# Column halves for the product inside a chunk, PSUM operands for softplus, and a copy of the first tables inside SBUF

### What does this kernel compute?

```python
dt = softplus(dt + dt_bias)
A_dt = -exp(A_log) * dt                       # per token and head
x_dt = x * dt[..., None]
A_cumsum = cumsum(A_dt, inside a chunk)
Lmat = exp(segment_sum(A_dt))                 # 128 x 128, lower triangle, per chunk and head
Gm = einsum('bclhn,bcshn->bclsh', C, B)
M = Gm * Lmat
Y_diag = einsum('bclsh,bcshp->bclhp', M, x_dt)  # the product inside a chunk
Y_off = einsum('bclhn,bchpn->bclhp', C, states) * exp(A_cumsum)
y = Y_diag + Y_off + D * x
```

### What does the change do?

There are three parts. The product inside a chunk writes two halves of the PSUM partitions, each with 64 columns of the weights, so twice as many matmuls, each with half the weights and the same 64 columns streamed. In softplus, the operands `t` and `u` move from SBUF to PSUM banks 4, 5 and 2, 3, and two later VectorE operations read the transposed sums and dt from PSUM in place of their SBUF copies. The tables of the first head step are copied inside SBUF, ahead of the store of all tables, in place of being loaded back from DRAM after it.

```diff
--- before.py
+++ after.py
@@ -58,6 +58,7 @@
 PRE = 7
 POOL_UNITS = 2
 UNIT_SLOTS = [0, 1, 3, 4, 6]
+COL_TILES = (slice(0, 64), slice(64, 128))
 
 
 def build(nc, x, w_unit, w_gate, w_out, conv_wb, dt_bias, a_log, d_skip, w_down, out):
@@ -188,6 +189,8 @@
         p_dt = psum[:, 2:4, :].rearrange("p b n -> p (b n)").rearrange("p (c h) -> p c h", c=NCH)
         p_acs = psum[:, 4:6, :].rearrange("p b n -> p (b n)").rearrange("p (c h) -> p c h", c=NCH)
 
+        p_half = psum[:, 2:4, :].rearrange("p b n -> p (b n)").rearrange("p (c l) -> p c l", c=NCH)
+        p_exp = psum[:, 4:6, :].rearrange("p b n -> p (b n)").rearrange("p (c l) -> p c l", c=NCH)
         prod_b = psum[:, 6:8, :].rearrange("p b n -> p (b n)")
 
         def pre_prod(u):
@@ -323,18 +326,22 @@
             for u in range(PRE, PRE + 2):
                 sp.wait_ge(sem["unit_l"], u - 1)
                 load_unit(u, unit_tile(0, 0, u - PRE))
+            sp.dma_start(dskip[0][:, :], d_skip[bass.ds(0, HH)].partition_broadcast(128)).then_inc(sem["tab_in0"], 16)
             sp.wait_ge(sem["dtdec"], 1)
+            sp.dma_start(tabs[0][:, 0:4, :, :].rearrange("p k c h -> p (k c h)"),
+                         tab_stage[:, 0, :, :, :].rearrange("p k c h -> p (k c h)")).then_inc(sem["tab_in0"], 16)
+            sp.wait_ge(sem["e_last"], 1)
+            sp.dma_start(tabs[0][:, 4, :, :].rearrange("p c h -> p (c h)"),
+                         e_stage[:, 0, :, :].rearrange("p c h -> p (c h)")).then_inc(sem["tab_in0"], 16)
+            load_abc(1, 1, 0)
             sp.dma_start(tabs_d.rearrange("s p n -> p s n"),
                          xch[1][:, :, :].rearrange("p a n -> p (a n)").rearrange("p (s n) -> p s n", s=HSTEPS)
                          ).then_inc(sem["tabs_out"], 16)
-            sp.wait_ge(sem["e_last"], 1)
             sp.dma_start(e_last_d.rearrange("s p n -> p s n"),
                          bc_next[:, 0, :].rearrange("p (s n) -> p s n", s=HSTEPS)).then_inc(sem["tabs_out"], 16)
-            load_abc(1, 1, 0)
-            sp.wait_ge(sem["tabs_out"], 32)
-            load_tabs(0, 0)
             sp.wait_ge(sem["gate_l"], KT)
             sp.dma_start(raw[:, :], w_out[0, :, :]).then_inc(sem["raw_in"], 16)
+            sp.wait_ge(sem["tabs_out"], 32)
 
             def group(g, first, last):
                 for half in range(2):
@@ -582,7 +589,7 @@
                 act.wait_ge(sem["dt_lin"], i + 1)
                 act.activation(half_of(a_dt, i), half_of(soft, i), ACT.Abs).then_inc(sem["dt_abs"], 1)
                 act.wait_ge(sem["dt_abs"], i + 1)
-                act.activation(half_of(a_dt, i), half_of(a_dt, i), ACT.Exp, scale=-1.0).then_inc(sem["dt_exp"], 1)
+                act.activation(half_of(p_exp, i), half_of(a_dt, i), ACT.Exp, scale=-1.0).then_inc(sem["dt_exp"], 1)
             unit_high(2, 0, False)
             unit_high(3, 1, False)
 
@@ -803,10 +810,10 @@
             dve.wait_ge(sem["cw_in"], 16)
             dve.tensor_scalar(cw[:, :, :], cw[:, :, :], 0.5, None, ALU.mult).then_inc(sem["cw_half"], 1)
 
-            u_half, series = abc[0][:, :, :], abc[1][:, :, :]
+            series = abc[1][:, :, :]
 
             def softplus_step(k, i):
-                t, u, r, v = (half_of(ap, i) for ap in (a_dt, u_half, series, soft))
+                t, u, r, v = (half_of(ap, i) for ap in (p_exp, p_half, series, soft))
                 if k == 0:
                     dve.wait_ge(sem["dt_exp"], i + 1)
                 else:
@@ -859,11 +866,11 @@
             dve.wait_ge(sem["nacs"], 3)
             dve.wait_ge(sem["last_in"], 16)
             dve.wait_ge(sem["e_tab"], 1)
-            dve.tensor_tensor(acs_t, last_bc, acs_t, ALU.subtract).then_inc(sem["decay_in"], 1)
+            dve.tensor_tensor(acs_t, last_bc, p_acs, ALU.subtract).then_inc(sem["decay_in"], 1)
             pre_silu(4)
             dve.wait_ge(sem["decay"], 1)
             dve.tensor_tensor(tab_stage[:, :, 2, :, :], acs_t.rearrange(by_step, s=HSTEPS),
-                              dts.rearrange(by_step, s=HSTEPS), ALU.mult).then_inc(sem["dtdec"], 1)
+                              p_dt.rearrange(by_step, s=HSTEPS), ALU.mult).then_inc(sem["dtdec"], 1)
             pre_taps(5)
             pre_silu(5)
             pre_taps(6)
@@ -1098,7 +1105,8 @@
                             pe.wait_ge(sem["y"], n)
                         for h in range(HH):
                             hc = slice(h * HEAD_P, (h + 1) * HEAD_P)
-                            mm = pe.matmul(p_ydiag[:, hc], abc[c % 2][:, h, :], xdt[:, hc], start=True, stop=True)
+                            for rows in COL_TILES:
+                                mm = pe.matmul(p_ydiag[rows, hc], abc[c % 2][:, h, rows], xdt[:, hc], start=True, stop=True)
                         mm.then_inc(sem["ydiag"], 1)
                         if c < NCH - 1 or more:
                             if c == NCH - 1:
```

### Where does the old version spend its time?

One profiled execution on the slowest core, in us unless ns is written; L12 is line 12 of the kernel. 1 busy time (PEld: TensorE's weight loads), 2 busy tenths in 40 slices (PEclk: granted clock), 3 DMA queues, 4 the chain that ended last, 5 costly groups with the idle time before them and its releaser, 6 DMA issues. The chain is left out here.

```text
span 1987.3 us, 29759 instructions
## 1 busy us (share of the span) xinstructions
PE 1897.3 (95%) x9512; PEld 1531.8 (77%) x9512; DVE 1531.7 (77%) x1847; ACT 988.6 (50%) x2216; POOL 1147.8 (58%) x851
## 2 busy tenths in 40 slices
PE   6489999999999999999999999999999999888996
PEld 5368888887878778888788878877888888666885
DVE  7878777778787777778777777687778877795777
ACT  5355545555455555545545455554555555432431
POOL 3575756656656665665756656556665665732533
PEclk9799999999999999999999999999999999988998
DMA  3331222221222222222212221222122222201211
GB/s 105 106 98 70 83 65 78 80 78 43 85 75 84 64 80 80 75 73 69 85 64 79 80 78 44 83 75 85 64 75 83 75 68 77 94 22 54 69 43 43
DMA packets 55530, 145.54 MB, mean 73 GB/s; under 512 B 11841, under 2 KB 17089, under 8 KB 51266
## 3 DMA queue, kind: packets, MB, share of 16 engines
q1 hardware_dynamic: 55362, 143.46, 21.7%
HBM read 138.19 MB, written 5.25 MB: 72 GB/s over the span
## 5 line engine op out<-in xcount | busy, mean ns | idle before, releaser
L698 DVE SCALAR_TENSOR_TENSOR xch<-psum,cw,xch 128x1023 f32<-128x1023 f32 x180 | 229.7, 1276 | 222.4 <-ACT xch L522 222.3
L544 ACT ACTIVATE abc<-abc,tabs 128x128 f32<-128x128 f32 x1024 | 312.8, 388 | 53.3 <-POOL abc L422 52.3
L1101 PEld LDWEIGHTS psum<-xdt,abc 128*128 128x128 f32 x2048 | 250.7, 193 | 67.9 <-issue 51.4
L472 POOL TENSOR_TENSOR xdec<-xtok,tabs 128x512 f32<-128x512 f32 x112 | 153.3, 1369 | 246.4 <-ACT xtok L549 232.1
L476 POOL TENSOR_TENSOR xdt<-xtok,tabs 128x512 f32<-128x512 f32 x128 | 202.8, 1584 | 159.1 <-ACT xtok L549 159.1
L957 PE MATMUL psum<-xt_h,unit_wh 128*128 128x512 f32 x656 | 259.1, 395 | 20.4 <-DVE bc L698 12.4
L957 PE MATMUL psum<-xt_l,unit_wh 128*128 128x512 f32 x656 | 257.1, 392 | 0.0
L957 PE MATMUL psum<-xt_h,unit_wl 128*128 128x512 f32 x656 | 256.8, 391 | 0.0
L1101 PE MATMUL psum<-xdt,abc 128*128 128x64 f32 x2048 | 245.8, 274 | 10.6 <-DVE abc L882 10.6
L882 DVE TENSOR_TENSOR abc<-abc,gb 128x1024 f32<-128x1024 f32 x128 | 183.7, 1435 | 41.6 <-ACT gb L552 20.1
L957 PE MATMUL psum<-out_wh,zt_h 128*128 128x512 f32 x512 | 214.0, 418 | 0.0
(11 more groups left out here) (172 smaller groups left out, 4192.7 us busy)
## 6 DMA issues: line engine op xcount, KB each, us to landing
abc<-acs_scratch SPq DMA_DIRECT2D x128, 512.0 KB, 3.7
unit_raw<-w_unit SPq DMA_DIRECT2D x79, 256.0 KB, 2.7
raw<-w_out SPq DMA_DIRECT2D x16, 1026.0 KB, 6.4
raw<-w_gate SPq DMA_DIRECT2D x16, 1024.0 KB, 4.8
f_raw<-w_unit SPq DMA_DIRECT2D x20, 256.0 KB, 2.6
down_raw<-w_down SPq DMA_DIRECT2D x11, 256.0 KB, 2.8
acc<-x SPq DMA_DIRECT2D x2, 1024.0 KB, 6.7
tables_scratch<-xch SPq DMA_DIRECT2D x1, 2048.0 KB, 7.7
```

The source lines that it names most:

```text
L472: pool.tensor_tensor(heads(xdec[:, :]), heads(xtok[:, :]), per_head(tb[:, 2, c, :]), ALU.mult).then_inc(sem["xdec"], 1)
L544: last = act.activation(abc[c % 2][:, h, :], abc[c % 2][:, h, :], ACT.Exp, bias=tabs[half][:, 0, c, h:h + 1])
L698: dve.scalar_tensor_tensor(dst[:, j:TOK], prod[:, 0:TOK - j], w[:, 3 - j:4 - j], dst[:, j:TOK], ALU.mult, ALU.add).then_inc(sem["tap"], 1)
L1101: mm = pe.matmul(p_ydiag[:, hc], abc[c % 2][:, h, :], xdt[:, hc], start=True, stop=True)
```

### How fast was the old version?

| what | value |
|---|---|
| time, median of 3 (lowest to highest) | 1991.11 us (1990.74 to 1992.73) |
| the profiled execution: its own time / span of its profile | 1989.4 us / 1987.3 us |
| TensorE (PE) busy | 1897.3 us, 95% |
| weight loads (PEld) busy | 1531.8 us, 77% |
| VectorE (DVE) busy | 1531.7 us, 77% |
| ScalarE (ACT) busy | 988.6 us, 50% |
| GpSimd (POOL) busy | 1147.8 us, 58% |
| PE busy from 110 to 1787 us (the loop) | 1657.38 of 1677 us |
| PE busy from 30 to 60 us, from 60 to 91 us | 20.57 of 30 us, 15.07 of 31 us |
| PE matmuls of L1101 | 2048 of 128x64, 245.8 us busy |
| weight loads of L1101 | 2048 of 128x128, 250.7 us busy |

### What happened to the run time?

The kernel now needs 2.7% less time.

The changed kernel takes 1936.83 us (1936.19 to 1939.54, 4 runs) against 1990.92 us before: a ratio of 0.973, 95% interval 0.9713 to 0.9747. The prediction was 1946 us.

The account below looks back on a forecast made before the run. The prediction took PE to bound the loop and VectorE the stretch ahead of it. From 1991 us it took 32 us for the loop and 13 us ahead of it, giving 1946 us, range 1872 to 2008 us.

Parts of the forecast that it names:

- The loop is bound by PE, and the weight loads set the pace of this product: In the loop: PE busy 1657 of 1677 us; product inside a chunk paced by 16 weight loads, about 0.11 us each.
- The 2.05 us that I gave the product: Product inside a chunk: its time in a turn, from its first weight load to the next group's.
- A gain of 0.25 us a turn, between a full overlap (0.9 us) and none: Product inside a chunk: halves gain between side by side (115 us) and one after another (nothing); 32 us taken.
- What PE saves goes to the end time: In the loop: the 0.25 us a turn on PE was subtracted whole from the kernel's time, 32 us.
- Ahead of the loop 13 us, since VectorE carries the whole stretch: Before the loop: softplus about 10 us, table operations 2 us, first tables about 1 us, all showing in the end time.
- its six slow steps: Softplus on VectorE ahead of the loop: with an operand in PSUM, from 14.7 us to 4.5, about 10 us.
- The two table operations: VectorE ahead of the loop: from 2.28 us to 1.25 each, 2 us gained.
- the first tables: First chunk: the first step's tables arrive sooner than by way of DRAM, about 1 us gained.
- Slower, 2016 us, if the halves go one after the other: Loop: fixed instruction cost and drain, 0.3 us a turn or 38 us, less 13; slower by over 0.2%: 0.17.

### Why was the prediction right, and where its terms were off?

The changed kernel takes 1936.83 us where 1990.92 were measured before and 1946 predicted. The main cause of the gain is that the two column halves of TensorE's array load weights and multiply side by side. With the halves alone, and nothing changed ahead of the loop, the kernel takes 1942.66 us against 1989.79: 47.1 us, where the whole change gave 54.1. With the same half products ordered so that neighbours fall in the same half of the array it takes 2006.93 us.

**The loop is bound by PE, and the weight loads set the pace of this product.** Right for whole weights. A load of 128 columns and its matmul of 64 streamed columns took 108 ns (16 in 1.73 us); a load of 64 columns and its matmul, with the next one in the same half, took 57 ns (32 in 1.83 us), of which the matmul alone may account for an estimated 54. The 2.05 us that I gave the product counted a first load that ran under the state product; from its first matmul to the transposes it took 1.73 us. Time that goes with the columns of the weights is what the Trainium skill states in "TensorE: Matmul & The Clock Gate", section "LDWEIGHTS (loading the stationary operand)", and this trace agrees as far as it goes: half the columns took at most 57 ns where all took 108.

**A gain of 0.25 us a turn, between a full overlap (0.9 us) and none.** The mechanism was right and the size was off. The overlap is real and large: 34 ns for each load with its matmul in place of 57 ns, with a matmul of either half starting within 7 ns of the other's. The product fell by 0.65 us, not by 0.9; the pass into and out of the halved array costs 0.09 and 0.05 us a turn. The loop gained 46.3 us: 0.35 us a turn, and 1.8 us more in the last product, which before the change had run at a granted clock of 0.61 and after it at 1.00. The Trainium skill, in "TensorEngine Tiling (Array Packing)", section "Key Properties", says that tiles can load and multiply in parallel and that a change of the tiling mode drains the engine. The trace agrees with both: 0.65 us gained inside the group, 0.14 us more around it.

**What PE saves goes to the end time.** I had put no price on this, and it cost about a third: 0.51 us a turn on PE is 65 us, and the loop gave 46. About half of the loss is in the 24 turns without a projection unit in odd head steps, which gained 2.6 us together where 0.51 us each would be 12.2. There PE waits for ScalarE to copy the transposed tokens out of PSUM, a copy that stands behind VectorE's taps, a tanh and eight exponentials. Those for chunks 2 and 5 went only from 9.88 to 9.84 us, where turns with a unit went from 15.33 to 14.80. When the copy was moved ahead of the last two exponentials, 0.6 us earlier, a chain on VectorE that ends 0.2 us before it took its place, the turns for chunk 7 grew by 0.4 us with PE waiting more for the matrix that the exponentials make, and the kernel took 1939.95 us. So moving the copy does not give the gain back. Another 4 us are in the seven turns that open an even head step, which came out 0.1 us longer on average; why was not settled, nor why the others fell a little short.

**Ahead of the loop 13 us, since VectorE carries the whole stretch.** The step that failed is that all 13 us would reach the end time: the stretch gave 6.8 us in the trace, and with the product put back to whole weights the kernel was 7.3 us faster than before. The terms themselves came out. Softplus did better than forecast, 17.6 us in place of 30.0, and its six slow steps went from 14.7 to 4.2 us where 4.5 had been forecast. The two table operations fell from 2.28 us to 1.22 as forecast. The wait of 0.88 us for the first tables went away, and the time from the first transposes to the first product fell from 6.67 to 5.56 us. What was missed is that VectorE's next operations, eight scans with two SBUF operands, moved to a time in which GpSimd works: 12.38 us for 4.51, so that they ended only 2.5 us earlier than before. With their operand in PSUM they took 2.60 us beside the same work of GpSimd. The Trainium skill says in "SBUF — State Buffer", section "Who interferes with whom", that a VectorE instruction with two SBUF inputs contends with a GpSimd instruction that reads SBUF, and one with at most one SBUF input does not, outside the modes that use two ports. The scans agree with both halves of it.

**Slower, 2016 us, if the halves go one after the other.** That did not happen, but its mechanism has a measured price now: 2006.93 us, in the order that keeps neighbours in one half. That is 24.5 us, or 0.19 us a turn, over the same kernel with whole weights, where I had put 0.3 us a turn.

### What carries over to other kernels?

Where a matmul streams so few columns that its weight load sets the pace, as here with float32, 128 columns of weights and 64 streamed, try the weights in column halves and alternate the halves from one instruction to the next. Split without alternating, this kernel was slower than with whole weights (2006.93 against 1982.45 us). Price the entry and the exit of the group (0.14 us here), and then look for the chains on other engines that were just hidden: in this loop two of them stood within 0.2 us of each other, and starting one of them earlier gave nothing. Where two engines contend for SBUF, follow what moves under the other engine's work once an operation gets faster; here the loss passed from softplus to the scans, and from the scans to the taps.

### What did the runs show that was not expected?

- Twice the instructions took less time: 32 loads and matmuls of half the width took 1.08 us in a turn, 16 of the whole width 1.73 us.
- The order of the same 32 instructions in the program is worth 2006.93 - 1936.83 = 70 us here (1.83 against 1.08 us a turn).
- Eight scans of 128x128 took 2.60, 4.51 or 12.38 us, by where their second operand lay and what GpSimd did.
- A copy moved 3 us earlier made the kernel 33 us slower. It set GpSimd to work under VectorE's operations (one product went from 0.69 to 1.31 us) and made the exponentials end later; the share of each was not measured.
